# Mixture-of-experts image and text model on one core: last image's exponentials, routing order, first expert blocks and attention's opening

**Trace summary.** One profiled execution on the slowest core, in us unless ns is written; L12 is line 12 of the kernel. 1 busy time (PEld: TensorE's weight loads), 2 busy tenths in 40 slices (PEclk: granted clock), 3 DMA queues, 4 the chain that ended last, 5 costly groups with the idle time before them and its releaser, 6 DMA issues.

```text
span 363.8 us, 9763 instructions
## 1 busy us (share of the span) xinstructions
PE 338.1 (93%) x3329; PEld 299.7 (82%) x3329; DVE 286.6 (79%) x583; ACT 212.2 (58%) x533; POOL 108.1 (30%) x192
## 2 busy tenths in 40 slices
PE   4799999999999999999978999799999999999991
PEld 2477777888888888888855989799999999999991
DVE  1886879999898989988997466868878878877870
ACT  1553377777676777777752455447657656566540
POOL 5452522222222222220003213205233234243231
PEclk9999999999999999999998999999999999999998
DMA  7462089910000000000018796727466575562000
GB/s 191 155 220 87 25 271 349 328 57 28 28 26 26 23 25 18 25 26 29 13 35 308 264 388 199 269 87 245 161 242 220 169 254 199 183 245 85 30 2 0
DMA packets 24350, 50.35 MB, mean 138 GB/s; under 512 B 2130, under 2 KB 14587, under 8 KB 24195
## 3 DMA queue, kind: packets, MB, share of 16 engines
q1 hardware_dynamic: 20699, 41.56, 34.3%
q0 software_dynamic: 2816, 7.64, 6.3%
q10 hardware_dynamic: 808, 0.79, 0.7%
HBM read 43.78 MB, written 6.62 MB: 139 GB/s over the span
## 4 chain that ended last, share of the span: by engine, by line
PE 78%; DVE 7%; DMA 4%; ACT 4%; issue 3%; POOL 1%; DVEq 0%; SPq 0%; POOLq 0%; ACTq 0%
PE bank L1111 18%; PE bank L1124 14%; PE bank L920 7%; PE bank L993 6%; PE bank L857 4%; PE bank L1018 4%; PE bank L1075 4%; PE bank L926 3%; PE bank L1082 3%; PE bank L1037 3%; DMA rows_room<-token_rows,from_row 2%; DMA experts<-in_x_dram 2%; ACT w_ring L738 2%; PE bank L1138 2%; PE bank L1096 1%
## 5 line engine op out<-in xcount | busy, mean ns | idle before, releaser
L1111 PE MATMUL bank<-blkT,w_ring 128*128 128x128 f32 x704 | 82.7, 275 | 0.0
L1111 PEld LDWEIGHTS bank<-blkT,w_ring 128*128 128x128 f32 x704 | 80.7, 192 | 0.1
L792 ACT ACTIVATE w_up<-experts 128x1024 fp32r x38 | 38.1, 1053 | 40.2 <-PE bank L1124 40.2
L802 ACT ACTIVATE rows_room<-bank,b1T 128x128 f32<-128x128 f32 x176 | 49.7, 365 | 15.3 <-PE bank L1111 14.7
L576 POOL DMA_INDIRECT rows_room<-token_rows,from_row x22 | 22.9, 1040 | 97.9 <-DVE blk_out L1673 92.3
L1124 PE MATMUL bank<-w_up,act_up 128*128 128x256 f32 x152 | 45.2, 298 | 1.9 <-DVE w_low L1658 1.9
L1658 DVE TENSOR_TENSOR w_low<-experts,w_up 128x1024 fp32r<-128x1024 f32 x38 | 44.7, 1217 | 0.0
L1124 PE MATMUL bank<-w_up,act_low 128*128 128x256 f32 x152 | 43.7, 287 | 0.0
L1124 PE MATMUL bank<-w_low,act_up 128*128 128x256 f32 x152 | 43.4, 286 | 0.0
L1512 DVE TENSOR_REDUCE smax<-bank 114x4 f32<-114x456 f32 x64 | 38.5, 624 | 2.5 <-PE bank L1018 0.9
L519 POOL TENSOR_TENSOR rs<-mv,eps 114x1 f32<-114x1 f32 (+1 forms) x31 | 6.0, 195 | 109.7 <-DVE mv L1594 89.6
(11 more groups left out here) (182 smaller groups left out, 637.1 us busy)
## 6 DMA issues: line engine op xcount, KB each, us to landing
w_ring<-in_L_ffn_w_dram SPq DMA_DIRECT2D x22, 1024.0 KB, 5.2
experts<-in_L_ffn_w_dram SPq DMA_DIRECT2D x8, 1024.0 KB, 12.6
token_rows<-work SPq DMA_DIRECT2D x16, 228.0 KB
experts<-in_x_dram SPq DMA_DIRECT2D x3, 576.0 KB, 6.7
rows_room<-in_txt_dram SPq DMA_DIRECT2D x1, 1232.0 KB
attn_w<-in_L_ffn_b_dram SPq DMA_DIRECT2D x1, 1024.0 KB, 9.4
experts<-in_L_tok_W_proj_dram ACTq DMA_DIRECT2D x2, 384.0 KB, 5.7
experts<-in_L_attn_w_attn_dram SPq DMA_DIRECT2D x1, 768.0 KB, 4.8
```

Of the source, the lines that this page charges most:

```text
L792: act.activation(w2_up[:, part, :], w2_sb[:, bass.ds(e, 1), part, :], ACT.Copy)\
L802: ins = act.activation(actT[:, par, c, :], bank[2 * par + c // 4][:, c % 4 * 128:(c % 4 + 1) * 128], ACT.Gelu, bias=b1T[:, bass.ds(e * FC ...
L1111: ins = pe.matmul(bank[2 * par + n][:, j * 128:(j + 1) * 128], w1_now[:, slot, c, f * 128:(f + 1) * 128], blkT[:, par, c, :], start=(c == ...
```

**Old kernel.**

| what | value |
|---|---|
| median of 3 runs | 364.49 us (364.02 to 365.88) |
| the profiled execution | 365.54 us, span 363.8 us |
| TensorE matmul busy | 338.1 us, 93% of the span |
| VectorE busy | 286.6 us, 79% |
| ScalarE busy | 212.2 us, 58% |
| GpSimd busy | 108.1 us, 30% |
| granted TensorE clock, mean | 0.987 |

**Computes.**

```python
h = patch_embed(x)            # layernorm, (768 -> 256) projection, layernorm, class token, positions
h = concatenate([h, txt], axis=1)                       # 16 x 114 x 256
h = h + attention(layernorm(h))                         # 16 heads of 16, causal softmax
xf = layernorm(h)
idx = argmax(softmax(xf @ gate_w)); w = probability of idx
h = h + w * (gelu(xf @ w1[idx] + b1[idx]) @ w2[idx] + b2[idx])   # 8 experts, hidden width 1024
```

**Patch.**

- In the step of the last image's scores, all four groups are exponentiated from PSUM with the negated largest as bias; VectorE no longer subtracts there. VectorE's routing steps in this step move together: slots and tags of the first 13 images now come before the layernorm statistics of image 14.
- `keep_awake` ahead of the first `tell` goes from 10 matmuls to 5.
- The first half of `hidden` of block 2 goes ahead of the second `tell`.
- On VectorE, the second part's weights and their tags come before `copy_block(4, 0)`, and the split of block 3 directly behind it, ahead of `finish_block` of block 2.
- In attention's opening, the last patch tile's product is cut in two around `norm_T(0, 0)`, the first `project_qk` goes ahead of the masks, the transpose of b1 goes behind them, and the last tile's rows are written between two of VectorE's maxima.

```diff
@@ -660,8 +660,6 @@
                 keep_wT(g)
-            act.wait_ge(wT_ps, 5)
-            act.activation(b1T[:, :], bank[6][:, 0:X * FC], ACT.Copy).then_inc(wT_copied, 1)
             act.wait_ge(v_ones, 1)
@@ -709,6 +707,8 @@
             copy_xnT(1, 1)
+            act.wait_ge(wT_ps, 5)
+            act.activation(b1T[:, :], bank[6][:, 0:X * FC], ACT.Copy).then_inc(wT_copied, 1)
             copy_v(0, 0)
@@ -739,13 +739,13 @@

-                def exponentiate_scores():
-                    act.wait_ge(max_done, NG * f + 1)
+                def exponentiate_scores(g):
+                    act.wait_ge(max_done, NG * f + g + 1)
                     if not early(f, 1):
-                        act.wait_ge(pT_ps, NG * (f - 1) + 1)
+                        act.wait_ge(pT_ps, NG * (f - 1) + g + 1)
                     for h in range(HG):
-                        ins = act.activation(probs[:, 0, h, :], bank[2][0:T, h * T:(h + 1) * T], ACT.Exp,
-                                             bias=smax[:, 0, h:h + 1])
+                        ins = act.activation(probs[:, g, h, :], bank[2 + g][0:T, h * T:(h + 1) * T], ACT.Exp,
+                                             bias=smax[:, g, h:h + 1])
                     ins.then_inc(exp_done, 1)
@@ -757,17 +757,23 @@
                     keep_ranks()
-                if f is not None:
-                    exponentiate_scores()
-                    if n is not None:
-                        copy_q(n)
+                if f is not None and n is None:
+                    exponentiate_scores(0)
+                    exponentiate_scores(1)
+                    copy_pT(0)
+                    exponentiate_scores(2)
+                    copy_pT(1)
+                    exponentiate_scores(3)
+                    copy_pT(2, pT2_copied)
+                    copy_pT(3)
+                elif f is not None:
+                    exponentiate_scores(0)
+                    copy_q(n)
                     exponentiate(1)
...
                     copy_pT(1)
-                    if n is None:
-                        copy_pT(2, pT2_copied)
                     copy_pT(3)
@@ -898,11 +904,7 @@
             weight_T(3)
-            pe.wait_ge(wT_copied, 3)
-            pe.wait_ge(ld_const, 32)
-            pe.transpose(bank[6][:, 0:X * FC], b1_nat[:, :], ident[0:X * FC, 0:X * FC]).then_inc(wT_ps, 1)
-            patch_mm(5)
-            pe.wait_ge(wT_copied, 5)
+            patch_mm(5, range(0, PC // 2))

@@ -974,14 +976,18 @@
             norm_T(0, 0)
+            patch_mm(5, range(PC // 2, PC))
+            pe.wait_ge(wT_copied, 4)
+            project_qk(0, 0)
             for g in range(NG - 1):
...
                 mask(g)
-            project_qk(0, 0)
+            norm_T(1, 1)
+            pe.wait_ge(ld_const, 32)
+            pe.transpose(bank[6][:, 0:X * FC], b1_nat[:, :], ident[0:X * FC, 0:X * FC]).then_inc(wT_ps, 1)
             pe.wait_ge(pz_biased, TILES)
             mask(NG - 1)
-            norm_T(1, 1)
             pe.wait_ge(v_ones, 1)
@@ -1022,6 +1028,7 @@
                     pe.wait_ge(xnT_copied, 2)
+                    pe.wait_ge(wT_copied, 5)
                     project_v(0, 0)
@@ -1066,7 +1073,7 @@
                         pe.wait_ge(ranks_kept, 2)
-                        keep_awake(10, A)
+                        keep_awake(5, A)
                         pe.wait_ge(tokens_tagged, 1)
@@ -1167,9 +1174,10 @@
             down_whole(0, 0, e, 1)
+            hidden(2, 2, [0])
             pe.wait_ge(tokens_tagged, 2)
             tell(OX[:, TELLS:TELLS + 2 * LATE], tagged2, B, 0, 2).then_inc(tokens_ps, 1)
-            hidden(2, 2)
+            hidden(2, 2, [1])
             block_T(3, 3)
@@ -1310,7 +1318,6 @@
             tile_stats(TILES - 1)
-            tile_rows(TILES - 1)

@@ -1510,7 +1517,7 @@
                     dve.tensor_reduce(smax[:, g, :], bank[2 + g][0:T, 0:HG * T].rearrange("p (h t) -> p h t", h=HG),
-                                      AX.X, ALU.max, negate=(g == 0)).then_inc(max_done, 1)
+                                      AX.X, ALU.max, negate=(g == 0 or n is None)).then_inc(max_done, 1)

@@ -1541,26 +1548,25 @@
                         largest(1)
+                        tile_rows(TILES - 1)
                     if routing:
                         compare_counts()
-                    largest(2)
-                    if routing:
+                        largest(2)
                         sum_full()
-                    subtract_largest(1)
-                    if routing:
                         end_full()
-                    largest(3)
-                    if routing:
+                        largest(3)
                         cap_full()
-                    subtract_largest(2)
-                    if routing:
                         compare_blocks(EARLY, early_end[0:1, 1:])
                         early_slots()
-                    subtract_largest(3)
-                    if routing:
                         count_ends(EARLY)
...
                         keep_experts(0, EARLY)
+                    else:
+                        largest(2)
+                        subtract_largest(1)
+                        largest(3)
+                        subtract_largest(2)
+                        subtract_largest(3)
                 if choosing:
@@ -1579,16 +1585,24 @@
                         rest_of_weight(first_part, 0)
+                    if routing:
+                        keep_logits(r)
+                        own_slots(FIRST)
+                        sum_slots(FIRST)
+                        whole_slots(FIRST)
+                        part_slots(FIRST)
+                        cast_slots(FIRST)
+                        find_blocks(in_blk1, FIRST, 0, EARLY)
+                        find_slots(0, FIRST)
+                        tag(tagged1, in_blk1, 0, 2).then_inc(tokens_tagged, 1)
                     dve.wait_ge(resid_done, b + 1)
...
                         shift_logits(0, FIRST)
-                    if routing:
-                        own_slots(FIRST)
                     if ending:
...
                     dve.wait_ge(ln2_chain, b + 1)
-                if r is not None and not choosing:
+                if r is not None and not choosing and not routing:
                     keep_logits(r)
@@ -1610,14 +1624,6 @@
                     choose(0, FIRST)
-                if routing:
-                    sum_slots(FIRST)
-                    whole_slots(FIRST)
-                    part_slots(FIRST)
-                    cast_slots(FIRST)
-                    find_blocks(in_blk1, FIRST, 0, EARLY)
-                    find_slots(0, FIRST)
-                    tag(tagged1, in_blk1, 0, 2).then_inc(tokens_tagged, 1)
                 if ending:
@@ -1741,7 +1747,6 @@
             finish_block(1, 1, expert_of((0, 1), first))
-            copy_block(4, 0)
             dve.wait_ge(l_exp, 2)
@@ -1749,6 +1754,10 @@
             tag(tagged2, in_blk2, 2, 2 + PIECES).then_inc(weights_tagged, 1)
+            copy_block(4, 0)
+            split_act(3, 1)
+            for half in range(2):
+                lower_w2(3, half, expert_of((0, 3), first))
             late_blocks = slice(EARLY, NBLK)
@@ -1756,9 +1765,6 @@
             finish_block(2, 2, expert_of((0, 2), first))
-            split_act(3, 1)
-            for half in range(2):
-                lower_w2(3, half, expert_of((0, 3), first))
             dve.wait_ge(weights_ps, 2)
...
             copy_block(5, 1)
```

**Estimate beforehand.** TensorE was taken to bound the kernel, with matmuls in 93% of the span. The terms 1.9 + 1.7 + 0.6 - 0.4 + 0.3 + 0.3 = 4.4 us gave 360.1 us, range 358.4 to 362.6.

**After the run.** Run time went down by 1.2%.

The changed kernel took 361.57 us (median of 14 runs, 360.3 to 366.58) where the kernel before took 366.41 us beside it on the same chips (14 runs). The ratio is 0.9876, with a 95% interval of 0.9852 to 0.9899. On the 364.49 us of the table of before the ratio gives 0.9876 x 364.49 = 360.0 us, between 359.1 and 360.8 us. The profiled execution took 360.64 us with a span of 358.9 us, 4.9 us under the span of before.

What follows compares the result with a forecast made beforehand.

Steps and rivals of the forecast that it cites:

- The main cause: Ahead of block 3's lower-part matmuls: weights ready at about 231 us, not 234; 1.9 us for wait, probably 1.7 for clock.
- all else: Terms outside block 3: hidden layer 0.6 us, block 6's gather 0.4 lost, last image's step 0.3, opening 0.3.
- The clock step: Block 3's 24 lower-part matmuls, 4.62 us against 2.88 us next block: clock lowered by idle time, probably 1.7 us gained.
- The half hidden layer ahead of the second token list: Half of block 2's hidden layer, moved ahead of the second token list, fills a wait: 0.6 us gained.
- The late gather of block 6: Block 2 finished about 2 us later, so block 6's gather may come late: 0.4 us lost.
- The last image's step: Tags at about 191 us instead of 192.4, token list at about 192.5 instead of 192.9: 0.3 us gained.
- The fall of the clock that it feared here: Later exponentials idle TensorE; clock stays low through projection, gathers of blocks 6 onward set pace: no gain, about 364.5 us.
- The opening: Attention's opening starts its scores about 0.4 us sooner, VectorE's tile rows give part back: 0.3 us gained.
- two small terms: Block 6's gather coming late, 0.4 us lost, and attention's opening, 0.3 us gained.

**Why the prediction was right, and which of its steps missed.**

**The main cause, as predicted: block 3's lower weights came late, and the wait made the clock fall.** In the kernel before, TensorE stood idle 1.9 us ahead of block 3's product, because VectorE split that block's activations and weights only behind tags, row numbers and the finish of block 2. The 24 matmuls then took 4.62 us instead of 2.88 us, at a granted clock that fell to 0.50, 1.2 GHz. The change moves the split ahead; the product starts at once and takes 2.87 us at 2.4 GHz. This alone, put into the kernel before, gave a ratio of 0.992 (0.9887 to 0.9953), 2.9 us of 364.49 us, and 2.9 us in the span; the whole change gave 0.9876, 4.5 us. With it taken out of the changed kernel the 1.9 us wait and the 4.62 us product were back, and the span grew from 358.9 us to 363.0 us.

**The share of this part in the timed runs is smaller than predicted.** The prediction counted 3.6 us for wait and clock and 0.8 us for all else. In the timed runs the split alone gave 2.9 us (1.7 to 4.1), and the changed kernel with the split in its old place was only 2.0 us slower than the changed one (known to about 1 us) and still 2.6 us (1.5 to 3.6) faster than the kernel before. So the total fits better than its parts, and that is in part luck; where the time of the rest is gained is open, as the traces show little of it.

**The clock step was right in its mechanism, slightly over-sized.** The prediction read the 1.7 us above the next block's product as a clock that fell through idleness. Nine matmuls whose result nobody reads, put into the wait of the kernel before with the weights as late as ever, kept the granted clock at 1.00, and the product took 3.10 us: 1.5 us are the clock, and 0.2 us are overlap with the instructions ahead, which a product loses behind a wait. That is one trace; the timed runs of that kernel (ratio 0.9981, 0.9948 to 1.0015) don't resolve a gain. The Trainium skill (TensorE: Matmul & The Clock Gate, Part 1) says that the gate passes all pulses or half of them, by how busy TensorE has been; the traces agree, with 1.00 and 0.50 as the two levels around this product.

**The half hidden layer ahead of the second token list: right.** It was to fill a 0.6 us wait. The wait is gone. But the second token list now comes later (214.17 us instead of 213.35 us), so block 4's gather starts later, and its transposition waits 0.25 us for it. From block 0's hidden layer to block 3's product, the gain without the 1.89 us wait is 2.48 - 0.11 - 1.89 = 0.5 us.

**The late gather of block 6: missed.** The prediction took off 0.4 us because block 2 is finished about 2 us later. It is finished later, at 233 us instead of 230.9 us, but block 6's transposition, at 237.7 us in the changed kernel, doesn't wait for its gather. The term was 0.

**The last image's step: right in size, by another path.** With its biased groups ScalarE ends the step's last copy 0.8 us later than before (1.2 us were expected), and VectorE's tags begin 1.35 us sooner; with five keep-awake matmuls instead of ten the first token list begins 1.27 us sooner, counted from the last image's scores, where 0.4 us were expected. Of this 0.34 us reach block 0's hidden layer, against 0.3 us counted: VectorE reads the list behind image 14's normalisation, as predicted, and TensorE then waits 1.17 us for block 1's gather, a wait that the prediction did not name. The fall of the clock that it feared here came in part: in the changed kernel the granted clock is 0.50 at 192 to 194 us, and the last image's sums and weighted values take 2.9 us instead of 1.9 us. But the clock had fallen in the kernel before too (0.50 at 191 to 193 us), and the later gathers did not set the pace. So the size came out in part by luck.

**The opening: missed.** 0.3 us were expected; counted from the last transposition of the attention weights, the last image's scores begin 0.23 us later than before. The scores of the first image do begin 0.61 us sooner. But the last patch tile's rows, now written between two of VectorE's maxima, start the eight loads of the second expert weights 1.1 us later; SyncE's queue stores the first normalised rows only behind them, and VectorE's residual waits 0.55 us for that store at 74 us. With those rows written in their old place the wait is gone, and the last image's scores begin 0.63 us sooner than in the changed kernel. The prediction followed those rows to VectorE's next work, and not to the queue that waits for them.

So the sum came out (4.4 us predicted, 4.5 us measured) with two small terms wrong in opposite directions. Of the 4.9 us between the two profiled spans, 1.89 us are the wait and 1.75 us the slower product behind it, 1.5 us of them the clock; of 0.55 us behind block 3 about 0.3 us are a shorter wait for a gather, the rest is not accounted for. The timed runs know the part of block 3 to about 1 us.

**What to carry to other kernels.**

Price a TensorE wait with the matmuls behind it: compare their time with that of the same matmuls one block later, and look at the granted clock; here a 1.9 us wait cost 3.6 us in the trace. Where the wait can't be taken away, a few matmuls that nobody reads can keep the clock, as nine did here in one trace, though the timed runs did not show a gain. When an operation moves, follow what its result releases, transfers and their queue included, to the first buffer that comes free too late.

**What was not expected of the hardware.**

The clock around the first token list differs between executions that have the same instructions there. Stretches of the kernel before, and of the kernel with block 3's split alone, which is the same up to there:

```profile
191.00:193.00 2.00, 2.00 (x9) 1.11 (x8) 1.71 (x3) 0.00 (x0) 0.00 (x0) 0.50 0.97 385
```

```profile
191.00:193.00 2.00, 1.33 (x8) 0.67 (x7) 2.00 (x3) 0.00 (x0) 0.00 (x0) 1.00 0.76 285
```

In the first the clock is 0.50, in the second 1.00. The ten keep-awake matmuls there took 3.41 us in the kernel before, and with block 3's split alone

```profile
190.19 2.10 PE L836 MATMUL bank<-mask_bf,ident_bf 114*114 114x456 bf16 x10 [0.76 <-ACT w_ring L738]
```

Likewise the five keep-awake matmuls took 1.44 us in the changed kernel and 2.12 us in the kernel with the tile's rows moved back. The Trainium skill (TensorE: Matmul & The Clock Gate, Part 1) says of the warm-up at a kernel's start that the number of matmuls at the low clock varies between runs of one kernel; these traces show the like in the middle of one. A single trace of such a stretch therefore says little about a change of a few tenths of a microsecond. Block 3's product was slow in both traces that had the wait, and in none of the four that had it gone or filled; that is two traces against four, of which one had the wait filled.
